# Output products of an attention loop as three two-byte products, with the lower half made by GpSimd

## The edit

The output product of the passes' pairs 0 to 6 (14 of the 16; the last pair keeps the four-byte form) becomes three products of two-byte operands for each tile of 128 tokens: lower half of the outputs times upper half of Wp, upper half of the outputs times lower half of Wp, upper times upper, summed in PSUM. Wp is multiplied by 64 before it is split, by ScalarE (upper half) and VectorE (lower half) once, and VectorE divides by 64 when it adds the product to the tokens. The upper half of the turned outputs is read in place, as every second two-byte word; the lower half is made by GpSimd after the step 14 or 20 of a pass, and TensorE waits for it. The uses of `bank_x` move from the steps 16, 18 and 21 to 17, 19 and 23, and six splits of V on GpSimd from step 15 + 16k to 9 + 16k.

```diff
--- before.py
+++ after.py
@@ -143,7 +143,7 @@
     V_BY_VECTOR, V_HI_BY_POOL = (1, 3, 5, 14, 15), (0, 2, 4, 6, 7, 8, 9)
     V_BY_POOL = [n for n in range(V_N) if n not in V_BY_VECTOR]
     V_SOON = [n for n in V_BY_POOL if n < T]
-    V_LATER_AT = {15 + 16 * k: n for k, n in enumerate(V_BY_POOL[len(V_SOON):])}
+    V_LATER_AT = {9 + 16 * k: n for k, n in enumerate(V_BY_POOL[len(V_SOON):])}
     BIAS_AT, COPIES_USED_UNTIL = {152 + 32 * (t // 3) + (1, 4, 7)[t % 3]: t for t in range(T)}, 15
     WARM_UP, WARM = 14, (3, 0)
     BY_VECTOR = (STEPS - 3, STEPS - 1)
@@ -151,7 +151,9 @@
     QUARTER_AT = 100
     DEQUANT_AT, STAGE_AT = (98, 106, 114, 122), 12
 
-    X_AT = {1: ("q", 0), 4: ("q", 1), 7: ("k", 0), 10: ("k", 1), 13: ("turn", 0), 16: ("y", 0), 18: ("turn", 1), 21: ("y", 1)}
+    X_AT = {1: ("q", 0), 4: ("q", 1), 7: ("k", 0), 10: ("k", 1), 13: ("turn", 0), 17: ("y", 0), 19: ("turn", 1), 23: ("y", 1)}
+    SPLIT_O_AT = {14: 0, 20: 1}
+    WP_HI_AT, WP_LO_AT, WP_SCALE = (34, 36), (38, 40), 64.0
     LAST_AT = ((-6, "turn"), (-4, "y"))
     FIRST_USES = [("k", 0, 0), ("k", 1, 0), ("q", 0, 0), ("q", 1, 0)]
     x_uses = FIRST_USES + [(w, c, i + 1 if w in "qk" else i - 1) for i in range(PAIRS) for w, c in X_AT.values()
@@ -186,6 +188,11 @@
         wv_raw = probs[:, 4:6, :].rearrange("p k n -> p (k n)")
         wv_hi, wv_lo = (sb(f"wv_{part}", [P, H * E], F32R)[:] for part in ("hi", "lo"))
         bp_rows = sb("bp_rows", [P, P], F32)[:]
+        wp_hi, wp_lo = (sb(f"wp_{part}", [P, PAIRS, P], F16) for part in ("hi", "lo"))
+        o_lo = sb("o_turned_lo", [P, CH], F16)
+        o_hi = o_turned[:].bitcast(BF16).rearrange("p (q two) -> p q two", two=2)[:, :, 1]
+        wp_high, wp_split, o_split = sem("wp_hi_ready"), sem("wp_lo_ready"), sem("o_turned_lo_ready")
+        split_y = lambda use: use[2] < PAIRS - 1
         bank_s, bank_m = ([ps(f"bank_{n}{j}") for j in range(2)] for n in "sm")
         bank_o, bank_x = [ps(f"bank_o{j}") for j in range(3)], ps("bank_x")
         bank_v = [bank_s[0], bank_s[1], bank_o[0], bank_o[1]]
@@ -324,10 +331,18 @@
 
             def times_wp(use):
                 x_bank_free(use)
-                pe.wait_ge(wp_in, 16)
+                _, c, i = use
+                if split_y(use):
+                    pe.wait_ge(wp_split, len(WP_LO_AT))
+                    pe.wait_ge(o_split, 2 * i + c + 1)
                 for t in range(4):
-                    last = nc.tensor.matmul(x_bank(use)[:, t * P:(t + 1) * P], o_turned[:, t * P:(t + 1) * P], wp[:, use[2], :],
-                                            start=True, stop=True)
+                    out, part = x_bank(use)[:, t * P:(t + 1) * P], slice(t * P, (t + 1) * P)
+                    if split_y(use):
+                        nc.tensor.matmul(out, o_lo[:, part], wp_hi[:, i, :], start=True, stop=False)
+                        nc.tensor.matmul(out, o_hi[:, part], wp_lo[:, i, :], start=False, stop=False)
+                        last = nc.tensor.matmul(out, o_hi[:, part], wp_hi[:, i, :], start=False, stop=True)
+                    else:
+                        last = nc.tensor.matmul(out, o_turned[:, part], wp[:, i, :], start=True, stop=True)
                 last.then_inc(x_filled, 1)
 
             def use_x(use):
@@ -471,6 +486,11 @@
                     act.wait_ge(o_added, 2 * step - 2)
                 nc.scalar.copy(o_parts[:, step % 2, 2 * g:2 * g + 2, :],
                                bank_o[n % 3][:, 0:2 * (P + 1)].rearrange("p (t v) -> p t v", t=2)).then_inc(o_taken, 1)
+
+            def upper_of_wp(k):
+                part = slice(k * PAIRS // 2, (k + 1) * PAIRS // 2)
+                act.wait_ge(wp_in, 16)
+                nc.scalar.mul(wp_hi[:, part], wp[:, part], WP_SCALE).then_inc(wp_high, 1)
 
             def take_wv(hb):
 
@@ -505,6 +525,8 @@
                 if G < ALL:
                     act.wait_ge(s_filled, G + 1)
                     nc.scalar.activation(probs[:, G % RING, :], bank_s[G % 2][:], ACT.Exp, scale=SCALE).then_inc(exp_done, 1)
+                if G in WP_HI_AT:
+                    upper_of_wp(WP_HI_AT.index(G))
                 if G == ALL:
                     act.wait_ge(keep["cols_in"], 32)
                     nc.scalar.activation(keep["unused"][:], ln["eps"][:, 0:1], ACT.Silu)
@@ -545,7 +567,11 @@
                     dve.wait_ge(bp_added, biased)
                 dve.wait_ge(x_filled, x_use[use] + 1)
                 xs = X[:, 4 * c:4 * c + 4, :]
-                nc.vector.tensor_tensor(xs, xs, x_bank(use)[:].rearrange("p (t d) -> p t d", d=P), ALU.add).then_inc(x_free, 1)
+                y = x_bank(use)[:].rearrange("p (t d) -> p t d", d=P)
+                if split_y(use):
+                    nc.vector.scalar_tensor_tensor(out=xs, in0=y, scalar=1 / WP_SCALE, in1=xs, op0=ALU.mult, op1=ALU.add).then_inc(x_free, 1)
+                else:
+                    nc.vector.tensor_tensor(xs, xs, y, ALU.add).then_inc(x_free, 1)
 
             def invert(step):
                 dve.wait_ge(o_taken, 2 * step + 2)
@@ -570,6 +596,12 @@
                 part = slice(n % 2 * w.shape[1] // 2, (n % 2 + 1) * w.shape[1] // 2)
                 nc.vector.scalar_tensor_tensor(out=w[:, part], in0=q[:, part], scalar=-128.0, in1=w[:, part],
                                                op0=ALU.add, op1=ALU.mult).then_inc(fq["dequantised"], 1)
+
+            def lower_of_wp(k):
+                part = slice(k * PAIRS // 2, (k + 1) * PAIRS // 2)
+                dve.wait_ge(wp_high, k + 1)
+                nc.vector.scalar_tensor_tensor(out=wp_lo[:, part], in0=wp[:, part], scalar=WP_SCALE, in1=wp_hi[:, part],
+                                               op0=ALU.mult, op1=ALU.subtract).then_inc(wp_split, 1)
 
             def split_wv(hb):
 
@@ -632,6 +664,8 @@
                     normalise_input(nc, dve, keep, range(4))
                 if G in DEQUANT_AT:
                     dequantise(DEQUANT_AT.index(G))
+                if G in WP_LO_AT:
+                    lower_of_wp(WP_LO_AT.index(G))
             enter_ffn(nc, dve, keep, 0)
             add_y(("y", 1, PAIRS - 1))
             dve.wait_ge(x_free, len(x_uses))
@@ -676,6 +710,11 @@
                 else:
                     pool.wait_ge(vhi_done, n + 1 - up_to(n, V_HI_BY_POOL))
                 nc.gpsimd.tensor_tensor(V[:, heads, tile, E + 1:2 * E + 1], copied, V[:, heads, tile, 0:E], ALU.subtract).then_inc(vlo_pool, 1)
+
+            def split_o(use):
+
+                pool.wait_ge(x_free, x_use[use] + 1)
+                nc.gpsimd.tensor_tensor(o_lo[:], o_turned[:], o_hi, ALU.subtract).then_inc(o_split, 1)
 
             def add_bias(t, i):
 
@@ -697,6 +736,8 @@
                     p = probs[:, G % RING, :]
                     hi = p.bitcast(BF16).rearrange("p (q two) -> p q two", two=2)[:, :, 1]
                     nc.gpsimd.tensor_tensor(probs_lo[:, G % RING, :], p, hi, ALU.subtract).then_inc(lo_pool, 1)
+                if G % 32 in SPLIT_O_AT and G > 32:
+                    split_o(("turn", SPLIT_O_AT[G % 32], G // 32 - 1))
                 step, rest = divmod(G - LAGS[1] - 1, UNITS)
                 if rest == 0 and 1 <= step and step - 1 not in BY_VECTOR:
                     pool.wait_ge(o_added, 2 * (step - 1))
```

## The program it belongs to

```python
def _L0_attn_ref(query, Wq, Wk, Wv, Wp, bp):
    B, N, D = query.shape              # 2, 1024, 128
    H, _, E = Wq.shape                 # 16, 128, 64
    q = einsum('bnd,hde->bhne', query, Wq) / sqrt(E)
    k = einsum('bmd,hde->bhme', query, Wk)
    v = einsum('bmd,hde->bhme', query, Wv)
    attn = softmax(einsum('bhne,bhme->bhnm', q, k), axis=-1)
    out = einsum('bhnm,bhme->bnhe', attn, v)
    out = swapaxes(out, -1, -2).reshape(B, N, E * H)
    return dot(out, Wp) + bp

x = layernorm(x + _L0_attn_ref(x, ...))
x = layernorm(x + _L0_ffn_ref(x, ...))
x = layernorm(x + _L1_attn_ref(x, ...))
x = layernorm(x + _L1_ffn_ref(x, ...))
```

## The kernel as it stood

| | before |
|---|---|
| device time, median of 3 runs | 407.57 us |
| profiled execution: its own time | 408.05 us |
| profiled execution: span of the slowest core | 405.7 us (the page: 405.4) |
| TensorE busy | 387.5 us (96%) |
| VectorE busy | 346.8 us (86%) |
| GpSimd busy | 282.5 us (70%) |
| ScalarE busy | 259.5 us (64%) |
| chain that ended last, share of TensorE | 84% |
| granted TensorE clock | 9 of 10 or more in all 40 slices |
| line 329, output product | 128 records, 17.0 us busy, 276 ns for one |
| line 322, transposes | 64 records, 272 ns for one |
| weight loads of lines 394 and 396 | 1024 each, 97 ns for one |

### Its profile

The page is one execution under the profiler, slowest core; times in us unless marked ns, Lnnn a source line. Parts: engine busy times, 40 slices in busy tenths (PEclk is TensorE's granted clock), DMA queues, the critical chain, the costliest instruction groups (busy, mean ns, idle before and its releaser), DMA issues.

```text
span 405.4 us, 12451 instructions; the slowest of 8 cores (404.9 to 405.7 us)
## 1 busy us (share of the span) xinstructions
PE 387.5 (96%) x3744; PEld 272.0 (67%) x3744; DVE 346.8 (86%) x671; ACT 259.5 (64%) x496; POOL 282.5 (70%) x312
## 2 busy tenths in 40 slices
PE   7999989999999999999999999999999989999895
PEld 6645556676667657656766676667666765778894
DVE  4889979899989999999899899988999776576886
ACT  4776656756675666666656766675666667674763
POOL 1755999897878787786879688866987663894000
PEclk9999999999999999999999999999999999999999
DMA  4651441143124203411441145106311100000000
GB/s 116 155 162 44 105 105 33 26 94 74 27 53 97 64 3 83 111 47 28 89 96 28 28 106 105 28 8 141 91 28 28 28 3 0 15 0 3 2 3 13
DMA packets 24208, 23.01 MB, mean 57 GB/s; under 512 B 6985, under 2 KB 15698, under 8 KB 24146
## 3 DMA queue, kind: packets, MB, share of 16 engines
q1 hardware_dynamic: 23858, 21.70, 22.9%
q10 hardware_dynamic: 288, 0.52, 0.5%
HBM read 9.34 MB, written 0.13 MB: 23 GB/s over the span
## 4 chain that ended last, share of the span: by engine, by line
PE 84%; DVE 5%; issue 4%; DMA 3%; ACT 2%; POOL 1%; DVEq 0%; ACTq 0%; POOLq 0%; SPq 0%
PE bank_m L353 14%; PE bank_o L394 13%; PE bank_s L371 13%; PE bank_s L364 12%; PE bank_o L396 7%; PE bank_x L329 4%; DVE maxes L527 2%; PE bank_x L322 2%; PE bank_x L309 2%; PE bank_x L315 2%; PE bank_x L312 2%; PE bank_s L885 2%; PE bank_s L105 1%; POOL probs_lo L699 1%; PE bank_s L980 1%
## 5 line engine op out<-in xcount | busy, mean ns | idle before, releaser
L507 ACT ACTIVATE probs<-bank_s 128x512 f32<-128x512 f32 x256 | 153.2, 598 | 90.8 <-PE bank_s L371 84.1
L699 POOL TENSOR_TENSOR probs_lo<-probs 128x512 f16<-128x512 f32 x159 | 172.3, 1097 | 45.0 <-ACT probs L507 44.8
L527 DVE TENSOR_REDUCE maxes<-bank_m 128x1 f32<-128x512 f32 x256 | 169.7, 681 | 13.8 <-PE bank_m L353 12.9
L394 PE MATMUL bank_o<-arena,probs 128*128 128x129 f16 x1024 | 122.6, 220 | 1.7 <-POOL probs_lo L699 1.5
L396 PE MATMUL bank_o<-arena,probs_lo 128*128 128x65 f16 x1024 | 115.8, 192 | 0.0
L394 PEld LDWEIGHTS bank_o<-arena,probs 128*128 128x128 bf16 x1024 | 93.8, 97 | 28.9 <-issue 9.7
L396 PEld LDWEIGHTS bank_o<-arena,probs_lo 128*128 128x128 f16 x1024 | 91.4, 97 | 21.8
L353 PE MATMUL bank_m<-ka,qa 128*128 128x512 f16 x256 | 97.4, 381 | 2.7 <-DVE maxes L527 2.3
L371 PE MATMUL bank_s<-qb,kb 65*128 65x512 bf16 x256 | 97.5, 381 | 0.9 <-DMA qb<-negmax 0.9
L364 PE MATMUL bank_s<-qa,ka 128*128 128x512 f16 x256 | 96.9, 378 | 0.0
L620 DVE TENSOR_TENSOR probs_lo<-probs 128x512 f16<-128x512 f32 x97 | 89.5, 924 | 1.1 <-ACT probs L507 0.7
(11 more groups left out here) (277 smaller groups left out, 540.7 us busy)
## 6 DMA issues: line engine op xcount, KB each, us to landing
moe_w<-in_moe_w SPq DMA_DIRECT2D x18, 256.0 KB
qa<-tq_hi SPq DMA_DIRECT2D x32, 128.0 KB, 2.3
ka<-tk_hi SPq DMA_DIRECT2D x16, 128.0 KB, 2.2
ka<-tk_lo SPq DMA_DIRECT2D x16, 128.0 KB, 2.4
kb<-tk_hi SPq DMA_DIRECT2D x16, 128.0 KB, 2.4
qb<-tq_lo SPq DMA_DIRECT2D x16, 128.0 KB, 2.4
probs<-in_xt ACTq DMA_DIRECT2D x2, 256.0 KB, 4.0
probs<-in_wv SPq DMA_DIRECT2D x2, 256.0 KB, 4.0
```

What stands on the lines that cost most here:

```text
L394: nc.tensor.matmul(bank[:, at:at + 2 * E + 1], hi[:, qs], v[:, 0:2 * E + 1], start=(kt == 0 and j == 0), stop=False, skip_group_check=True)
L507: nc.scalar.activation(probs[:, G % RING, :], bank_s[G % 2][:], ACT.Exp, scale=SCALE).then_inc(exp_done, 1)
L527: nc.vector.tensor_reduce(maxes[:, n % 2, j // HALVES, j % HALVES:j % HALVES + 1], bank_m[t % 2][:], AX.X, ALU.max).then_inc(m_reduced, 1)
L699: nc.gpsimd.tensor_tensor(probs_lo[:, G % RING, :], p, hi, ALU.subtract).then_inc(lo_pool, 1)
```

## Timing with the edit

Run time went up by 0.95%.

The changed kernel takes 411.69 us against 407.57 us. Some executions ran with a lowered clock on one half of the chip or on both, and every ratio, interval and time from here on is of the others alone, whose median is 411.40 us for the changed kernel and 407.57 us for the one before. By these the change takes 1.0095 times the time before, with a 95% interval of 1.0079 to 1.0111: it is slower by 3.8 us, not faster. In the profiled executions the slowest core goes from 405.7 to 409.5 us.

What follows compares the result with a forecast made beforehand. TensorE was taken to set the loop's pace: -3.5 us saved, +2.5 and +0.3 us of waits, about -0.7, then -1.2 us with waits absorbed by idle times. Forecast 406.4 us, between 404.0 and 409.5 us.

Steps and rivals of the forecast that it cites:

- each product 0.25 us shorter: Output products on TensorE: twelve two-byte products in 0.64 us replace 0.89 us, saving 3.5 us over fourteen.
- the weight loads as hidden: Two-byte output products: weight loads seem hidden, as probability products already load weights for every 65 or 129 columns.
- the whole saving: TensorE's output products: the 3.5 us saved enters the sum in full, since TensorE sets the pace.
- that slack thin: VectorE and ScalarE gain two operations each of about 0.6 us; their slack should take them, though VectorE's is thin.
- the wait for GpSimd: First chunk's output products: TensorE waits 0.5 us in the five passes that stage weights, about 2.5 us back.
- the second chunk's products: Second chunk's output products: come out about even with GpSimd's subtraction; 0.3 us allowed for them.
- what other idle time absorbs: TensorE's existing short idle times absorb a share of the waits, taking the sum from -0.7 to -1.2 us.
- the term of the first chunk's: First chunk's output products: product moves to 160.90 us, subtraction would end at 161.41; about 2.5 us over five passes.
- GpSimd's order from the old trace: GpSimd stages weights first, ends probability remainders at 160.39 us, then would end the new subtraction at 161.41.
- The rival that it named: GpSimd behind in every pass: all fourteen products wait about 0.7 us (9.8 us), about 414 us; no separate chance given.

## Afterwards

### Why the prediction was wrong

The main cause of the slowdown is that TensorE, the engine that sets the pace, now waits for GpSimd's new subtraction before five of its output products, 6.2 us in all; with that wait alone taken away the kernel took 406.84 us instead of 411.40 us (411.69 us in the median of all six executions). A second cost lies in the subtractions' mere running, 2.6 us with two-byte products: VectorE's subtractions take longer beside them, and TensorE then waits for VectorE.

Put together from kernels that add one thing at a time, in this order, beside what the prediction had for the same step:

| | us | step | predicted |
|---|---|---|---|
| before | 407.57 | | |
| only the places moved | 405.38 | -2.2 | 0 |
| and two-byte products, no subtraction | about 404.2 | -1.2 | -3.5 |
| and the subtractions, not waited for | 406.84 | +2.6 | 0 |
| and TensorE waits for them: the change | 411.40 | +4.6 | +2.3 |
| sum | | +3.8 | -1.2 |

The kernels ran on more than one chip; the kernel before took 407.3 to 407.6 us beside each of them.

Point by point:

- The prediction made each product 0.25 us shorter, 3.5 us in all. Measured 0.22 us and 3.1 us: close. It took the weight loads as hidden, and twelve products of 128 columns in 0.67 us bear that out.
- It let the whole saving reach the end. Only 1.2 us did. VectorE was already busy for 37.09 of 40 us, and where TensorE got ahead it waited for VectorE: its products start later than usual by 1.7 us more in sum than with four-byte products, 1.4 us of it before transposes that need the shared bank freed by VectorE's addition. The prediction called that slack thin but gave it no term.
- It put the wait for GpSimd at 0.5 us in five passes, 2.5 us, with 0.3 us for the second chunk's products and 0.5 us off for what other idle time absorbs. The passes were the right ones, and the second chunk's products started 0.4 us late in sum, but the term of the first chunk's was sized wrong: the waits were 2.1, 1.3, 0.9, 0.9 and 0.9 us, together 6.2, and the wait cost 4.6 us, twice the 2.3 of the prediction. In passes 1 and 2 the change itself puts a V split (1.62 us in pass 1) ahead of the staging of weights; the diff shows it, and the prediction read GpSimd's order from the old trace without it. With the V splits back in their old place no wait was longer than 0.9 us. In the other three passes the subtraction took up to 1.49 us instead of 1.02, and the handover to TensorE some 0.15 us more.
- More was absorbed than the 0.5 us of the prediction: on the cores that kept their clock, 6.2 us of waits made the loop 3.2 us longer (303.5 against 300.3 us without the wait), while TensorE's waits for VectorE's maxima fell from 2.7 to 1.5 us.
- It had no term for GpSimd's subtractions slowing VectorE. They lengthen VectorE's 97 probability remainders from 879 to 936 ns with four-byte products and from 889 to 951 ns with two-byte ones. With two-byte products they cost 2.6 us, of which 2.1 us show as later starts of the products that wait for VectorE's maxima; with four-byte products they cost 2.2 us by the time of a single execution and 1.3 us by the span of its slowest core. Against the kernel before there is no such loss to see, as the moved places had shortened the remainders from 921 to 879 ns; in the changed kernel they take 916 ns.
- It had no term for a loss of clock. Behind the 2.1 us wait six of eight cores ran some microseconds at a lower granted clock (0.74 in one 6 us stretch), and their loop took 305.0 us where that of the two cores that kept their clock took 303.5. So 1.5 of the 4.6 us are clock. With the V splits back in their old place no core showed the dip, and the kernel took 410.21 us although it gave up 1.75 us in pass 0.
- It priced the moved places at nothing. They gain 2.2 us by themselves, and hid part of the loss.
- The rival that it named, GpSimd falling behind with 414 us, had the right mechanism; it put the wait before all fourteen products, and it was before five.

What stays open: why the moved places shorten VectorE's remainders, and what the subtractions cost with four-byte products, 1.3 or 2.2 us. And a later place for the products was no cure: two steps later, the waits for GpSimd fell to 2.2 us, waits for VectorE took their place in part, and the kernel took 409.60 us.

### What to carry to other kernels

When a product is made cheaper by a helper operation on another engine, price the helper in three ways: where it ends in that engine's new order (with every other move that the same diff makes), what it slows on the engines that it runs beside, and only then what it saves. Be wary of putting an engine with a queue of its own between two steps of the one that sets the pace: here GpSimd had no idle time ahead of the step, and TensorE waited 6.2 us. A saving on the pacing engine can turn into waits for the next busiest one: of 3.1 us, 1.2 reached the end.

### What was not expected of the hardware

- Two subtractions with both operands in SBUF, one on VectorE and one on GpSimd, hold each other up. VectorE's took 0.67 us at the shortest and 1.25 us where it began 0.32 us behind GpSimd's of 1.04 us. GpSimd's took 1.49 us where it began at 123.59 us in the changed kernel, while one of VectorE's ran from 122.62 to 124.18 us.
- A single pause of TensorE of 2.1 us was followed by a lower granted clock on six cores and by none on the other two, in the same execution with the same program and an equally long pause. On core 2 the mean of the next 6 us (from 86 us on) was 0.74, and it stood at 0.50, the lower level, from 86 to 89 us. The dip cost each of the six 1.5 us. Behind pauses of 0.9 us, and of 1.3 us in pass 2, no core's clock fell.
